# A four-layer graph network: edge scatter released by groups, the node part kept in DRAM, and the last layer's norm and moments in another order

**Trace summary.** One profiled execution on the slowest core, in us unless ns is written; L12 is line 12 of the kernel. 1 busy time (PEld: TensorE's weight loads), 2 busy tenths in 40 slices (PEclk: granted clock), 3 DMA queues, 4 the chain that ended last, 5 costly groups with the idle time before them and its releaser, 6 DMA issues.

```text
span 1778.2 us, 24838 instructions
## 1 busy us (share of the span) xinstructions
PE 1349.4 (76%) x6711; PEld 842.9 (47%) x6711; DVE 1287.8 (72%) x3745; ACT 749.8 (42%) x1378; POOL 793.2 (45%) x641
## 2 busy tenths in 40 slices
PE   3666566788999955799999999999505578877592
PEld 3333333444555545567777677776404322222351
DVE  8899999612322165789999998998445999996515
ACT  0488887243443420133333333333000579888100
POOL 5122322000000007888888888888520478886000
PEclk9889988799999975699999999999555589999796
DMA  1111111133332103344444444444310000000001
GB/s 37 39 46 45 45 43 40 65 109 116 107 98 79 42 14 86 74 115 125 122 121 119 119 123 122 120 118 121 114 61 5 0 1 1 0 1 1 3 1 27
DMA packets 97502, 116.66 MB, mean 66 GB/s; under 512 B 47839, under 2 KB 89624, under 8 KB 97425
## 3 DMA queue, kind: packets, MB, share of 16 engines
q1 hardware_dynamic: 64081, 85.58, 15.1%
q0 software_dynamic: 33344, 30.15, 7.8%
HBM read 64.91 MB, written 50.29 MB: 65 GB/s over the span
## 4 chain that ended last, share of the span: by engine, by line
DVE 43%; PE 22%; DMA 15%; issue 10%; POOL 4%; ACT 3%; SPq 2%; DVEq 1%; ACTq 0%; POOLq 0%
PE PS L1226 9%; DVE arena L632 8%; DMA running_sums<-arena 7%; DVE arena L631 6%; DVE PS L1038 5%; DVE arena L1059 4%; DMA arena<-src_part,counts_T 3%; DVE arena L923 3%; DVE arena L899 3%; PE PS L1202 2%; POOL arena L525 2%; PE PS L1264 2%; DVE arena L909 2%; DMA dst_part_at_first_edge<-zeros 2%; POOL arena L536 2%
## 5 line engine op out<-in xcount | busy, mean ns | idle before, releaser
L525 POOL DMA_INDIRECT arena<-src_part,counts_T x345 | 434.4, 1259 | 105.2 <-issue 74.1
L546 POOL TENSOR_TENSOR arena<-arena 125x500 f32<-125x500 f32 (+1 forms) x175 | 196.0, 1147 | 134.2 <-ACT arena L1615 133.2
L1172 PE MATMUL PS<-arena 125*125 125x500 f16 x588 | 168.2, 446 | 90.0 <-DVE arena L632 77.9
L1226 PE MATMUL PS<-counts_T,arena 125*96 125x500 f16 (+1 forms) x1050 | 217.4, 364 | 7.7 <-DVE arena L731 7.7
L1440 PE MATMUL PS<-arena 125*97 125x500 f32 (+1 forms) x350 | 179.1, 616 | 40.6 <-DVE arena L1059 34.8
L632 DVE TENSOR_SCALAR arena<-arena 125x500 f16<-125x500 int16 x588 | 203.7, 346 | 0.0
L508 POOL DMA_INDIRECT dst_part_at_first_edge<-arena,row_of x25 | 34.7, 1388 | 356.1 <-DVEq L856 348.8
L1226 PEld LDWEIGHTS PS<-counts_T,arena 125*96 125x96 f16 x1050 | 120.4, 127 | 108.3 <-issue 36.8
L1172 PEld LDWEIGHTS PS<-arena 125*125 125x125 bf16 x588 | 93.1, 161 | 165.5 <-issue 140.2
L761 DVE TENSOR_TENSOR arena<-PS,arena 125x384 f32<-125x384 f32 (+1 forms) x21 | 10.8, 515 | 205.4 <-PE PS L1237 205.3
L631 DVE TENSOR_SCALAR arena<-arena 125x125 bf16<-125x125 int16 x588 | 156.1, 266 | 2.3 <-PE PS L1157 1.5
(11 more groups left out here) (310 smaller groups left out, 2581.8 us busy)
## 6 DMA issues: line engine op xcount, KB each, us to landing
dst_part_at_first_edge<-zeros SPq DMA_DIRECT2D x120, 166.0 KB
arena<-dst_part_at_first_edge SPq DMA_DIRECT2D x85, 234.4 KB
running_sums<-arena SPq DMA_DIRECT2D x85, 234.4 KB
arena<-src_part,counts_T POOLq DMA_INDIRECT x345
counts_T<-src_last_steps SPq DMA_DIRECT2D x21, 244.1 KB
lent_counts<-counts_T SPq DMA_DIRECT2D x6, 762.9 KB
counts_T<-lent_counts SPq DMA_DIRECT2D x1, 4577.6 KB
X<-x SPq DMA_DIRECT2D x2, 1171.9 KB
```

Source lines behind the costliest of these rows:

```text
L525: pool.indirect_dma_start(out=Z[:, slot, k, :], out_offset=None, in_=P_dram, in_offset=bass.IndirectOffsetOnAxis(ap=src_idx[:, i * G + k:i ...
L546: pool.tensor_tensor(v, v, dst_rows[:, k % 2, 0, 0:nn], ALU.add).then_inc(att_added, 1)
L1172: pe.matmul(PS[0:P, bass.ds(regs[j], B * W)], onehotL[:, hot(s), :], onehotR[hot(s)], start=False, stop=True, skip_group_check=True).then_ ...
L1226: last = pe.matmul(PS[0:D, 512 * (k % 2):512 * (k % 2) + nn], SPL[:, s, b, :] if isinstance(b, int) else SPL[:, s, bass.ds(b, 1), :].rearr ...
```

**Timings so far.**

| what | value |
|---|---|
| median of 3 runs | 1784.77 us (1781.54 to 1788.21) |
| the profiled execution: its time, its span | 1779.98 us, 1778.2 us |
| busy share of the span: TensorE, VectorE, ScalarE, GpSimd | 76%, 72%, 42%, 45% |
| gathers of source rows (L525, GpSimd) | 345, 434.4 us busy, 1,259 ns each |
| additions of 125 x 500 on GpSimd (L546) | 175, 196.0 us busy, 1,147 ns each |
| DMA, mean over the span | 66 GB/s |

**Task.**

```python
def _mlp(h, W, b, gamma, beta):            # second layer
    h = relu(h @ W + b)
    mu = mean(h, axis=0); var = mean(square(h - mu), axis=0)
    return gamma * (h - mu) * rsqrt(var + EPS) + beta
node_feat = _mlp(x, W_node, ...)
edge_feat = _mlp(edge_attr, W_edge, ...)
message = _mlp(concatenate([x[row], x[col], edge_feat], axis=1), W_msg, ...)
out = segment_sum(message, col) + node_feat
...
msg_sum = segment_sum(x[src], dst)         # last layer
neigh_mean = msg_sum / maximum(deg, 1.0)[:, None]
h = neigh_mean @ Wl.T + bl + x @ Wr.T
mu = h.mean(axis=0); var = h.var(axis=0)
out = relu((h - mu) * rsqrt(var + BN_EPS) * gamma + beta)
```

**Change tried.** In the edge layer `H` is copied out before the work on the destination list, and each group of five blocks is scattered once it is copied. ScalarE, not VectorE, takes the node part out of PSUM; it goes to DRAM and comes back behind the loop, where its batch norm now stands; the lent counts are read back after that. In the last layer the transposes are signalled by group. Sums and sums of squares of the outputs, less the mean of the first range, grow while the products arrive. The final scale and shift of two of five groups go to GpSimd.

```diff
             for c in range(3):
                 load_attr(0, c)
+            sp.wait_ge(prod_used, EDGE_PRODUCTS + 3 * NG + 1)
+            sp.dma_start(NF_dram.rearrange("(b p) c -> p b c", p=P), NF).then_inc(nf_stored, 16)
             load_dst(0, 0)
-            sp.wait_ge(node_part_done, 1)
+            sp.wait_ge(nf_stored, 16)
             load_src(0)
             chunks(sp, traffic)
...
             sp.wait_ge(rpart_psum, NCH)
+            sp.dma_start(NF, NF_dram.rearrange("(b p) c -> p b c", p=P)).then_inc(nf_back, 16)
+            sp.wait_ge(node_part_done, 1)
             sp.dma_start(CT_lent, CT_dram).then_inc(ct_back, 16)
...
-            pool.wait_ge(pq_ready, 1)
+            pool.wait_ge(last_idx, 1)
             for k in range(5):
                 pool.wait_ge(d_zero[k], 16 * ZERO_GROUPS)
             for b in range(B):
+                if b % G == 0:
+                    pool.wait_ge(prod_used, EDGE_PRODUCTS + b // G + 1)
                 pool.indirect_dma_start(out=F_dram, out_offset=bass.IndirectOffsetOnAxis(ap=row_of[:, 0, b:b + 1].bitcast(u32), axis=0),
...
-            pool.wait_ge(pq_ready, 3)
+            pool.wait_ge(prod_psum, EDGE_PRODUCTS + 3 * NG + 1)
             pool.wait_ge(ld_idx, 16)
...
+            pool.wait_ge(scale_ready, 1)
+            for g in range(BY_DVE, NG):
+                h = H[:, G * g:G * g + G, :]
+                pool.tensor_tensor(h, h, bn_rows[:, 1:2, :].to_broadcast([P, G, D]), ALU.mult).then_inc(scaled_by_pool, 1)
+                pool.wait_ge(scaled_by_pool, 2 * (g - BY_DVE) + 1)
+                pool.tensor_tensor(h, h, bn_rows[:, 0:1, :].to_broadcast([P, G, D]), ALU.add).then_inc(scaled_by_pool, 1)
...
-            dve.wait_ge(ct_stored, 16 * (B - LENT))
-            dve.memset(ea, 1.0).then_inc(ea_ones, 1)
-            dve.wait_ge(ld_dst, 16)
-            link(dve.tensor_copy(dst_first[:, :], dst_sb[:, 0:1]))
-            dve.tensor_tensor(same[:, 1:T], dst_sb[:, 1:T], dst_sb[:, 0:T - 1], ALU.is_equal).then_inc(q_step, 1)
-
...
+            products(copy_to(H))
+            dve.engine_nop().then_inc(pq_ready, 1)
+            dve.wait_ge(ct_stored, 16 * (B - LENT))
+            dve.memset(ea, 1.0).then_inc(ea_ones, 1)
+            dve.wait_ge(ld_dst, 16)
+            link(dve.tensor_copy(dst_first[:, :], dst_sb[:, 0:1]))
+            dve.tensor_tensor(same[:, 1:T], dst_sb[:, 1:T], dst_sb[:, 0:T - 1], ALU.is_equal).then_inc(q_step, 1)
+
             floor_div(lnm[:, :], upto_pos[:, 0, :], T)
...
-            products(copy_to(H))
-            dve.engine_nop().then_inc(pq_ready, 1)
             products(copy_to(Y))
...
-            products(relu_to_y)
-            dve.engine_nop().then_inc(pq_ready, 1)
...
             dve.wait_ge(p_stored, 16)
...
-            batch_norm(NF, Y, ROWS[:, 0:1, :], ROWS[:, 1:2, :],
-                       use=lambda bl: link(dve.tensor_tensor(X[:, bl, :], X[:, bl, :], NF[:, bl, :], ALU.add)),
-                       then=squares_summed)
-            dve.engine_nop().then_inc(node_part_done, 1)
+            dve.engine_nop().then_inc(y_free, 1)
...
             products(tails)
+
+            dve.wait_ge(ld_p, 16 * 8)
+            dve.wait_ge(nf_back, 16)
+            batch_norm(NF, Y, ROWS[:, 0:1, :], ROWS[:, 1:2, :],
+                       use=lambda bl: link(dve.tensor_tensor(X[:, bl, :], X[:, bl, :], NF[:, bl, :], ALU.add)))
+            dve.engine_nop().then_inc(node_part_done, 1)
             dve.wait_ge(last_here, 16 * B)
...
-            layer_norm(signal=False)
+            layer_norm()
+            dve.wait_ge(h_ready, n_ready[0])
...
-            dve.engine_nop().then_inc(h_ready, 1)
...
                 link(dve.tensor_tensor(H[:, bl, :], TMP[k], H[:, bl, :], ALU.add))
+                if k == 0:
+
+                    dve.tensor_reduce(bn_rows[:, 0, :], H[:, bl, :].rearrange("p b c -> p c b"), AX.X, ALU.add).then_inc(range_sum, 1)
+                    dve.wait_ge(shift_psum, 1)
+                    link(dve.tensor_scalar(shift_row, PS[0:P, 3584:3584 + D].unsqueeze(1), 1.0 / (nb * P), None, ALU.mult))
+                    link(dve.memset(DEV_SUMS, 0.0))
+                link(dve.tensor_tensor(TMP[k], H[:, bl, :], over_nodes(shift_row, nb), ALU.subtract))
+                for s in range(2):
+                    for b in range(0, nb, 2):
+                        some = min(2, nb - b)
+                        link(dve.tensor_tensor(DEV_SUMS[:, s, 0:some, :], DEV_SUMS[:, s, 0:some, :], TMP[k][:, b:b + some, :], ALU.add))
+                    if s == 0:
+                        link(dve.tensor_tensor(TMP[k], TMP[k], TMP[k], ALU.mult))
             summed_products(mean_part)
             dve.wait_ge(ld_p, 16 * 14)
-            batch_norm(H, Y, ROWS[:, 0:1, :], ROWS[:, 1:2, :],
-                       use=lambda bl: dve.scalar_tensor_tensor(X[:, bl, :], H[:, bl, :], 0.0, X[:, bl, :], ALU.max, ALU.add
-                                                               ).then_inc(out_ready, 1))
+            dve.tensor_reduce(bn_rows[:, :, :], DEV_SUMS.rearrange("p s b c -> p s c b"), AX.X, ALU.add).then_inc(moments_ready, 1)
+            dve.wait_ge(moments_psum, 1)
...
+            dve.tensor_tensor(mean_row, ROWS[:, 1:2, :], mean_row, ALU.subtract).then_inc(scale_ready, 1)
+            dve.wait_ge(scale_ready, 1)
+            for g in range(NG):
+                bl = slice(G * g, G * g + G)
+                if g < BY_DVE:
+                    link(dve.tensor_tensor(H[:, bl, :], H[:, bl, :], over_nodes(var_row, G), ALU.mult))
+                    link(dve.tensor_tensor(H[:, bl, :], H[:, bl, :], over_nodes(mean_row, G), ALU.add))
+                else:
+                    dve.wait_ge(scaled_by_pool, 2 * (g - BY_DVE) + 2)
+                dve.scalar_tensor_tensor(X[:, bl, :], H[:, bl, :], 0.0, X[:, bl, :], ALU.max, ALU.add).then_inc(out_ready, 1)
...
             products(7, D + 1)
             products(6, D)
-            products(5, D + 1)
             pe.wait_ge(top_ready, 4)
...
+            products(5, D + 1)
...
-            transposes()
+            transposes(grouped=True)
             products(1, D)
             packed_sums()
-            sums_over_lanes(0, 1)
+            pe.wait_ge(moments_ready, 1)
+            pe.matmul(PS[0:P, 3584:3584 + 2 * D], ones[:, :], bn_rows[:, :, :].rearrange("p s c -> p (s c)"), start=True, stop=True
+                      ).then_inc(moments_psum, 1)
...
+            act.wait_ge(ct_stored, 16 * (B - LENT))
+            for g in range(NG):
+                act.wait_ge(prod_psum, n_prod[0] + 1)
+                act.wait_ge(prod_used, n_prod[0])
+                act.activation(NF[:, G * g:G * g + G, :], PO[n_prod[0] % 2][0:P, :, 0:D], ACT.Relu).then_inc(prod_used, 1)
+                n_prod[0] += 1
```

More of the change, by code:

```diff
@@ L52 @@
 ZERO_GROUPS = T * D // ZW // 5
+EDGE_PRODUCTS = 2 * NG + 3 * (len(PB) + 1)
 LN_EPS = 1e-5
@@ L62 @@
 LN_SCALE = 4096.0
+BY_DVE = 3
 def build_program(nc, x, dst_tiles, src_tiles, dst_lanes, dst_runs, src_runs, src_last_steps, edge_attr_T, weights_T,
@@ L91, in build_program @@
         S_dram = nc.dram_tensor("running_sums", [E, D], fp32).ap()
+        NF_dram = nc.dram_tensor("node_part", [N, D], fp32).ap()
         CT_dram = nc.dram_tensor("lent_counts", [P, B - LENT, N], fp16).ap()
@@ L175, in build_program @@
         take(P, G * D)
-        msq = same[:, 0:D]
+        sq_row, msq = same[:, 0:D], same[:, 105:105 + D]
         dst_sb = QB[:, :, :, :].rearrange("p s k c -> p (s k c)")[:, 0:T].bitcast(i32)
@@ L226, in build_program @@
         W_low = WT[:, 3, :]
+        DEV_SUMS = WT[0:P, 4:8, :].rearrange("p (s b) c -> p s b c", s=2)
         low_rest = AR[:, 4960:5960].rearrange("p (s n) -> p s n", s=2)
@@ L261, in build_program @@
         zeros_set = sem("zeros_set")
+        nf_stored, nf_back = sem("nf_stored"), sem("nf_back")
         ct_done, ct_stored, ct_back = sem("ct_done"), sem("ct_stored"), sem("ct_back")
@@ L340, in build_program @@
         tb_ones = sem("tb_ones")
+        range_sum, shift_psum, spread, scale_ready, scaled_by_pool, moments_ready, moments_psum = (
+            sem("range_sum"), sem("shift_psum"), sem("spread"), sem("scale_ready"), sem("scaled_by_pool"),
+            sem("moments_ready"), sem("moments_psum"))
         out_ready, stored = sem("out_ready"), sem("stored")
@@ L652, in _ @@
             dve.engine_nop().then_inc(ct_done, 1)
-            n_prod, n_chain = [0], [0]
+            n_prod, n_chain, n_ready = [0], [0], [0]
             def over_blocks(v, nb=B):
@@ L681, in deviations, with layer_norm @@
                 link(dve.tensor_reduce(lnv[:, bl], Y[:, bl, :], AX.X, ALU.add))
-            def layer_norm(known=False, signal=True):
+            def layer_norm(known=False):
                 if not known:
@@ L691, in layer_norm @@
                     ins = dve.scalar_tensor_tensor(H[:, bl, :], H[:, bl, :], 0.0, over_blocks(lnv[:, bl], G), ALU.max, ALU.mult)
[L692 to L695, removed]
+                    ins.then_inc(h_ready, 1)
```

(47 more changed lines are left out.)

**Estimate beforehand.** GpSimd's scatter and gather issue was taken to pace the loop's start, with VectorE and TensorE waits bounding the last layer. Savings of 11 + 7.5 + 10 + 2.5 = 31 us gave about 1754 us, range 1743 to 1770.

**Effect.** Change in run time: -1.4%.

The changed kernel takes 1759.29 us (median of 4, 1754.61 to 1762.66) against 1784.97 for the kernel before (the median of 4, the runs ahead and one more): a ratio of 0.9855, with a 95% interval of 0.9825 to 0.9884. That is 25.7 us less. The forecast was 31 less, 1754 us, in a range of 1743 to 1770.

A forecast was written before the change was run, and what follows sets the result against it.

The forecast's parts named there:

- The loop comes 11 us earlier, since GpSimd's issue sets its start.: Start of the edge layer: H copied first and scatter released after one copy start it at about 659, loop 11 us earlier.
- The batch norm that leaves VectorE's path in front of the loop gains nothing more.: Start of the edge layer: moving the node part's batch norm away adds no gain, as GpSimd paces the first steps.
- Batch norm behind the loop fits, barely.: Behind the edge layer's loop: norm of 17.3 us and fifteen passes, about 28, fit VectorE's 31.93 us idle; nothing added.
- The forecast's way to a slower kernel: Node part's store delays loop's loads 20 us, read-back pushes batch norm and counts 12 past the gap: about 1797; chance 0.03.
- Transposes under the splits gain 7.5.: Last layer: TensorE's 25.89 us wait covers norm and splits; transposes by group go under the splits, gaining 7.5 us.
- The moments save 10.: Last layer: reductions ride under the matmuls, so 17.3 us from sums to scale become about 7, 10 saved.
- Two of five groups on GpSimd save 2.5.: End of the last layer: sharing two of five groups with GpSimd shortens the final work by 2.5 us.
- The forecast's 7.5 us: End of the last layer: expected length of the final 10 us once two of five groups go to GpSimd.

**Why the prediction was nearly right, and which term was not.**

**The measured outcome.** The kernel takes 25.7 us less, 1759.29 against 1784.97. With the last layer put back as before it took 1770.9 us, so the edge layer is worth 14.0 and the last layer 11.6. The main cause is the edge layer's scatter, which starts 11.5 us sooner: its data are copied 4.2 us sooner, ahead of work on a list that a DMA brings, and it waits for one group of five, 7.3 us less. With the destination part copied and scattered as before and all else as changed, the kernel took 1769.3 us, 10.0 of the 25.7 lost.

**"The loop comes 11 us earlier, since GpSimd's issue sets its start."** Right in size, and in mechanism for the changed kernel. The 25 scatters and the gather behind them take 41.9 us (658.50 to 700.41), about 1.6 each, and the gathers of source rows follow with pauses of 0.3 us. VectorE idles 27.07 us until the first rows are there at 711.13, 10.7 us after their gather; with the scatter put back it idles 35.47 us, until 723.62, 13.1 after it. The first gather starts at 700.41 instead of 713.83, and the pass over the gathered sums at 1296.97 instead of 1310.05. In the kernel before, though, VectorE did not wait for GpSimd there. Its batch norm of the node part ended with the first of these lines, its first step followed at once, and the chain of waits runs through that norm and not through the scatter:

```profile
727.33 0.66 DVE L883 TENSOR_TENSOR X<-X,counts_T 125x480 f32<-125x480 f32 x1
728.11 0.66 DVE L934 TENSOR_TENSOR arena<-PS,arena 125x480 f32<-125x480 f32 x1
```

With 10.7 to 13.1 us from the first gather to its rows, they were there at 724.5 to 727.0, an estimate from the two traces above; the norm was then the later of the two by 1 to 3.5 us. So the early scatter could pay in full only because the norm left too: by the medians it was worth 10.0 us with the norm behind the loop, and 6.6 (1770.6 less 1764.0) with the norm still in front, though a median is uncertain by about 5 us.

**"The batch norm that leaves VectorE's path in front of the loop gains nothing more."** Too strict by the traces, and not settled in size. With the batch norm alone put back in front, the kernel took 1764.0 us, 4.7 more, with intervals that overlap; with the scatter held back as well, 1770.6 against 1769.3 without, 1.3 more. While the scatter is late most of the batch norm hides behind it; once the scatter is early, VectorE begins its lists about 10 us later with the norm in front (78.9 us from the layer's start, not 68.3) and part of that comes through: the pass over the gathered sums is 2.3 to 6.4 us behind the four traces with the changed edge layer.

**"Batch norm behind the loop fits, barely."** Right: VectorE's wait for the gathered sums shrank from 31.93 to 0.35 us. The node part's store held back the first list of sources by about 2.5 us on the queue, of which VectorE felt 0.54, and the read-back came 5.4 us after VectorE was free for it. The forecast's way to a slower kernel, both of these pushing the path, did not occur.

**"Transposes under the splits gain 7.5."** The term was too large: 4.5 by the traces, and with the transposes put back behind the splits the kernel took 1766.0 us. Counted from the last addition to X, TensorE began its transposes 8.5 us sooner (15.2 us, not 23.7) and its node sums 6.1, but those at a lower clock. In the changed kernel it stops for 0.87 us among the products, until 1655.84, since VectorE, busy with the splits, takes the first ones out late. The granted clock over 1655 to 1661 and the 5.6 us behind has a mean of 0.70 and 0.72, a mix of full (2.4 GHz) and half (1.2 GHz); the same work was granted 1.00 before, and 0.96 and 1.00 with the transposes behind the splits. The first twelve matmuls of the sums took 4.13 us instead of 2.53. That the earlier transposes brought the lower clock is shown; that the stop is what brought it is not.

**"The moments save 10."** Right: from the second range of sums to the scale it is 65.4 us instead of 75.0, so 9.6. Two full reductions of 4.17 us and the passes between them are gone; the price is VectorE's extra work on the last two ranges, behind which its small reduction starts 5.8 us after TensorE's product of the last full range (1731.66 less 1725.87).

**"Two of five groups on GpSimd save 2.5."** This is the step that failed, with the wrong sign: it priced VectorE's passes as if GpSimd's beside them cost nothing. With all five groups on VectorE the kernel took 1756.0 us, 3.3 less than with the share, and from the scale to the end 17.6 us instead of 20.7; the medians' intervals overlap, so the 3.1 of the traces carry it. A VectorE pass over 125 x 480 took 1.53 to 1.64 us beside a GpSimd pass and 0.66 alone, and GpSimd's own took 1.49 to 1.67. So the five groups ended 10.7 us after the scale instead of 9.9, and the outputs came out in a bunch, the last three within 1.8 us, so that the tail behind the last pass grew from 7.8 to 10.0 us. The forecast's 7.5 us are about VectorE's eleven remaining passes at 0.67. The Trainium skill, "SBUF — State Buffer", section "SBUF: two separate sides", says that a VectorE instruction with two inputs in SBUF and a GpSimd one lock each other out of a port pair for a whole instruction; the durations agree with that: the pass that began 0.05 us ahead of GpSimd's first kept 0.66 us, the four that began while one ran took 1.53 or more.

The terms add up. In the last layer 4.5 and 9.6 less 3.1 make 11.0, and its traces are 11.1 us shorter; the forecast had 20. For the edge layer it had 11; the runs give 14.0 by the medians, 11.3 with only its start undone, and in the traces 13.1 at the gathered sums and 10.0 at the end of the attention. Where those 3 us go stays open. By the medians the last layer fell 8.4 short, some 5.6 of it the wrong sign of the GpSimd share, and the edge layer gave 3.0 more: that the two misses have opposite signs is luck, and it brought the total to within 5.3 us.

The wrong sign could have been read from the trace before. In the attention, GpSimd was adding from 1588.89 to 1594.09 while VectorE added to X (L1076), with both inputs in SBUF; that pass took 1.24 us, and 0.56 when GpSimd was idle. Of its six passes of this size three took 1.24 to 1.59 us and three 0.54 to 0.56 (start us, us, instruction):

```profile
1588.89 5.20 POOL L546 TENSOR_TENSOR arena<-arena 125x500 f32<-125x500 f32 x4 [0.71 <-ACT arena L1615]
...
1590.55 1.24 DVE L1076 TENSOR_TENSOR X<-X,arena 125x384 f32<-125x384 f32 x1
...
1641.58 0.56 DVE L1076 TENSOR_TENSOR X<-X,arena 125x384 f32<-125x384 f32 x1 [0.59 <-ACT arena L1635]
```

**What to carry to other kernels.**

Look at what the first instruction of a serial stream of indirect DMAs waits for, and release it by groups: here 11.5 us taken from it were worth 10.0 at the end. Then look at which engine is ready last where the loop begins: with VectorE's batch norm still in front the same step was worth 6.6 by the medians, and VectorE was the later there. Before a share of elementwise work goes to GpSimd, find in the trace a VectorE pass with two SBUF inputs that ran beside GpSimd and one that ran alone, and put the slower one in the sum; here the pair together was slower than VectorE by itself. When work is brought forward on TensorE, look for what the same trace shows of the granted clock behind work done in pieces; here 6.1 us of earlier start were worth 4.5.

**What the runs showed of the hardware that was not expected.**

- VectorE's 125 x 480 f32 passes: 0.66 us alone, 1.53 to 1.64 beside a GpSimd pass. All of them returned to 0.66 when GpSimd had no share, and the one that began 0.05 us ahead of GpSimd's had kept it.
- Five stores of 234 KB each: the span ended 7.8 us after the last of them could be issued where they came about 2 us apart, and 10.0 us after where the last three came within 1.8 us.
- TensorE was granted the full clock, 1.00, from 1651 to 1655, lost it in the next 6 us (0.70), at whose start it had waited 0.87 us for VectorE, and began the dense sums at half, 0.50. The windows of the changed kernel, columns as above:

```profile
1651.00:1655.00 4.00, 3.13 (x25) 2.75 (x25) 3.79 (x12) 1.36 (x2) 0.00 (x0) 1.00 0.00 0
...
1661.00:1663.00 2.00, 2.00 (x7) 0.67 (x6) 0.66 (x1) 0.00 (x0) 0.00 (x0) 0.50 0.00 0
```
